# Second half of wv ahead of the late modulation weights, and the gates built two groups earlier

## What was changed

The loads of the second half of wv, and of the third wk, are issued ahead of the fifth wq, the first wo and the first late modulation weights. ScalarE splits only the first chunk of that half before group 0; the other three, and the third wk, come behind the first two exponentials of group 0. The initial matmuls that warm TensorE multiply ones and no longer zeros, two more of them wait for the third and fourth tile of x, and the dummy matmuls behind the first scale and shift and in group 0 are taken out. q's low part comes ahead of v's on VectorE, and in group 0 the rotation of q comes behind the third normalisation. The gates are now the first two of the four late parts, and are made in groups 4 and 5, at the groups' ends, in place of groups 5 and 6; the projection of k that overwrites `kv_bank` waits for VectorE's reading of the gate.

```diff
@@ -35,7 +35,7 @@
 FIRST_COLS = [slice(0, P), slice(P, HID)]
 HALVES = [slice(0, HID // 2), slice(HID // 2, HID)]
 V_HALF = KV // 2
-LATE = [2, 4, 3, 5]
+LATE = [2, 5, 4, 3]
 MOD_ADDS = KC - 1
 
 
@@ -125,7 +125,7 @@
         wmod_in, bias_in = sem("wmod_in"), [sem(f"bias_in{n}") for n in range(2)]
         w12_in, w3_in, stored = [sem(f"w12_in{n}") for n in range(2)], sem("w3_in"), [sem(f"stored{n}") for n in range(2)]
 
-        zeros_made, c_tanh_made, c_raw, c_ready = sem("zeros_made"), sem("c_tanh_made"), sem("c_raw"), sem("c_ready")
+        ones_made, c_tanh_made, c_raw, c_ready = sem("ones_made"), sem("c_tanh_made"), sem("c_raw"), sem("c_ready")
         eps_made, moments_made, root_made = sem("eps_made"), sem("moments_made"), sem("root_made")
         x_normed, x_normed_act, norm_ready, x_turned = sem("x_normed"), sem("x_normed_act"), sem("norm_ready"), sem("x_turned")
         sc_summed, sc_made, sc_read = sem("sc_summed"), sem("sc_made"), sem("sc_read")
@@ -148,7 +148,7 @@
         x4_ready, down_made, y_made = sem("x4_ready"), sem("down_made"), sem("y_made")
 
 
-        mod_sums = [gates[0], mod_column[0], mod_column[1], gates[1]]
+        mod_sums = [*gates, *mod_column]
         w12_s, w3_s = [w12_first, wv_s[RAW]], v_s[0][RAW]
         h2_s = qT[RAW][:, :, :, :].rearrange("p t h w -> p t (h w)")
         x4_s = attn[:, KV % 2, :, :]
@@ -239,18 +239,16 @@
             load_wq(2)
             load_wq(3)
             sp.dma_start(mask_sb[:, :], mask).then_inc(mask_in, 16)
-            load_wmod(0)
-            load_wv_again(0)
+            for k in range(KC):
+                load_wv_again(k)
+            load_wk(2)
             load_wq(4)
-            load_wv_again(1)
+            load_wq(5)
 
             sp.wait_ge(x_turned, KC)
             sp.wait_ge(sc_made, KC)
             load_wo(0)
-            load_wv_again(2)
-            load_wq(5)
-            load_wk(2)
-            load_wv_again(3)
+            load_wmod(0)
             load_wo(1)
             load_wo(2)
             sp.dma_start(bias[RAW][0:2, :], b12).then_inc(bias_in[0], 16)
@@ -359,6 +357,8 @@
 
                 pe.wait_ge(wk_lo, g + 1)
                 pe.wait_ge(k_roped, g)
+                if g >= V_HALF + 2:
+                    pe.wait_ge(gate_scaled, g - V_HALF - 1)
                 if g >= 3:
                     pe.wait_ge(v_lo, min(g + NT - 1, 2 * NT))
                 todo = [(k, a, b) for k in range(KC) for a, b in PARTS]
@@ -466,11 +466,13 @@
                     pe.matmul(dst[:, cols], pick[:, row, :], bias[b][:, cols], start=(b == 0), stop=False)
 
 
-            pe.wait_ge(zeros_made, 1)
+            pe.wait_ge(ones_made, 1)
             warm(3, k_cos[:, :], kv_bank)
+            for i in range(2, NT):
+                pe.wait_ge(x_in[i], 16)
+                warm(1, k_cos[:, :], kv_bank)
             pe.wait_ge(c_ready, 1)
             scale_shift(0)
-            warm(2, ones_f[:, :], kv_bank)
             pe.wait_ge(ident_in, 16)
             turn_x(0)
             warm(5, ones_f[:, :], kv_bank)
@@ -500,9 +502,6 @@
                     attend(g - 1)
                 turn_p(g, 0)
                 scores(g, 2)
-                if g >= KV - 3:
-                    pe.wait_ge(k_roped, g + 2)
-                    late_rows((0, 3)[g - (KV - 3)], kv_bank)
                 if g >= 1:
                     project_q(g + 1)
                 turn_p(g, 1)
@@ -512,22 +511,19 @@
                 else:
                     project_out(g - 1, 0)
                 turn_q(g + 1)
-                if g == 0:
-                    warm(2, ones_f[:, :], out_bank)
                 turn_p(g, 2)
-                if g == 0:
-                    warm(2, ones_f[:, :], out_bank)
                 if 1 <= g < NT:
                     project_out(g - 1, 0)
+                if V_HALF <= g < V_HALF + 2:
+                    pe.wait_ge(k_roped, g + 2)
+                    late_rows(g - V_HALF, kv_bank)
                 if g == KV - 2:
-                    pe.wait_ge(mod_read, 2)
-                    late_columns(1, kv_bank[:, 0:KC])
-                    late_columns(2, kv_bank[:, KC:2 * KC])
+                    pe.wait_ge(k_roped, KV)
+                    late_columns(2, kv_bank[:, 0:KC])
+                    late_columns(3, kv_bank[:, KC:2 * KC])
                 if g >= 1:
                     project_out(g - 1, 1)
                 turn_p(g, 3)
-                if g == 0:
-                    warm(2, ones_f[:, :], out_bank)
 
             for r in range(NT):
                 scores(KV - 1, r)
@@ -726,7 +722,7 @@
 
 
             nc.vector.memset(ones_f[:, :], 1.0)
-            nc.vector.memset(k_cos[:, :], 0.0).then_inc(zeros_made, 1)
+            nc.vector.memset(k_cos[:, :], 1.0).then_inc(ones_made, 1)
             nc.vector.memset(eps_sb[:, :], EPS).then_inc(eps_made, 1)
             for i in range(NT):
                 dve.wait_ge(x_in[i], 16)
@@ -759,9 +755,9 @@
             rotate_k(0)
             dve.wait_ge(k_roped, 1)
             nc.vector.tensor_tensor(k_cos[:, :], k_cos[:, :], k_sin[:, :], ALU.add).then_inc(k_sum, 1)
+            q_low(0)
             v_low(0)
             v_low(1)
-            q_low(0)
             dve.wait_ge(k_hi, 1)
             low(kT[1][:, 0, :], k_cos[:, :], kT[0][:, 0, :], k_lo)
             v_low(2)
@@ -773,26 +769,21 @@
                 normalise(g, 0)
                 normalise(g, 1)
                 rotate_k(g + 1)
-                if g == 0:
-                    rotate_q(1)
                 maximum(g, 2)
                 p_low(g, 0)
                 normalise(g, 2)
-                if g >= KV - 3:
-                    dve.wait_ge(mod_made, g - (KV - 3) + 1)
-                    dve.wait_ge(k_sum, g + 2)
-                    gate_first(kv_bank, gates[g - (KV - 3)])
-                if g >= 1:
-                    rotate_q(g + 1)
+                rotate_q(g + 1)
                 maximum(g, 3)
                 p_low(g, 1)
                 normalise(g, 3)
-                if g >= KV - 3:
-                    gate_last(g - (KV - 3), gates[g - (KV - 3)])
                 q_low(g + 1)
                 if g < NT:
                     v_low(NT + g)
                 p_low(g, 2)
+                if V_HALF <= g < V_HALF + 2:
+                    dve.wait_ge(mod_made, g - V_HALF + 1)
+                    dve.wait_ge(k_sum, g + 2)
+                    gate_first(kv_bank, gates[g - V_HALF])
                 if g == KV - 2:
                     dve.wait_ge(mod_made, 4)
                     nc.vector.tensor_scalar(mod[:, 1, 1, :], kv_bank[:, 0:KC], -1.0, -1.0, ALU.mult, ALU.add)
@@ -801,6 +792,8 @@
                     nc.vector.tensor_copy(pick[:, :, :],
                                           ident[0:3, 0:3].unsqueeze(2).broadcast_to([3, 3, P])).then_inc(pick_made, 1)
                 p_low(g, 3)
+                if V_HALF <= g < V_HALF + 2:
+                    gate_last(g - V_HALF, gates[g - V_HALF])
 
             g = KV - 1
             maximum(g, 0)
@@ -943,20 +936,20 @@
             modulate(3)
             wk_high(1)
             wv_high(0, 1)
-            wv_high(1, 1)
+            q_high(0)
             v_high(0)
             v_high(1)
-            q_high(0)
             k_high(0)
             v_high(2)
             v_high(3)
-            wv_high(2, 1)
-            wv_high(3, 1)
-            wk_high(2)
 
             for g in range(KV - 1):
                 exponents(g, 0)
                 exponents(g, 1)
+                if g == 0:
+                    for k in range(1, KC):
+                        wv_high(k, 1)
+                    wk_high(2)
                 if g >= 1:
                     copy_attn(g - 1)
                 p_high(g, 0)
```

## What the kernel has to compute

```python
x = [2, 512, 512], 32 query heads, 8 key/value heads of 128, float32
mod = (silu(c) @ wmod).reshape(2, 6, 1, 512)
sa, ca, ga, sb, cb, gb = mod[:, 0..5]
ga = (2 * (ga >= 0) - 1) * maximum(abs(ga), 0.25)      # gb likewise
h = layernorm(x) * (1 + ca) + sa
q, k, v = h @ wq, h @ wk, h @ wv                        # k, v repeated 4 times over the heads
q, k = rope(q), rope(k)
p = softmax(where(causal, q @ k.T / sqrt(128), -inf))
x = x + ga * ((p @ v) @ wo)
h = layernorm(x) * (1 + cb) + sb
x1, x2 = split(h @ w12.T + b12)
x = x + gb * ((silu(x1) * x2) @ w3.T + b3)
```

## The kernel as it stood

| what | before |
|---|---|
| time, median of 3 (lowest to highest) | 209.34 us (208.13 to 211.11) |
| the profiled execution, its time | 206.84 us |
| its span on the slowest core | 204.6 us (cores 201.3 to 204.6) |
| PE busy | 186.3 us (91%) |
| DVE, ACT, POOL busy | 123.0, 85.1, 58.2 us |
| mean of one wv_lo, wk_lo on POOL | 1.28, 1.29 us |
| moved from HBM | 32.71 MB |

### Its profile

How to read it: one execution, slowest core, us unless ns; L and a number is a source line. 1 busy time by engine, 2 the same in 40 slices (tenths; PEclk the granted TensorE clock), 3 DMA queues, 4 the chain that set the end, 5 groups by cost and what they waited for, 6 DMA issues and landing times.

```text
span 204.6 us, 2518 instructions; the slowest of 8 cores (201.3 to 204.6 us)
## 1 busy us (share of the span) xinstructions
PE 186.3 (91%) x822; PEld 132.2 (65%) x822; DVE 123.0 (60%) x319; ACT 85.1 (42%) x191; POOL 58.2 (28%) x47
## 2 busy tenths in 40 slices
PE   6389979967988999999999999999899899899993
PEld 2089667745567775856777585674486476588572
DVE  2364461777799764857576576866978746627113
ACT  3254744154545325464553645563633406211210
POOL 0022402242431232226624532932762300000000
PEclk9955999996999999999999999999999999999999
DMA  5999999999880100009805931999994000000001
GB/s 75 251 196 213 334 267 303 366 258 340 241 316 14 51 0 0 0 6 308 354 4 185 337 147 35 299 285 321 349 360 202 2 0 3 0 0 0 0 3 51
DMA packets 10531, 33.14 MB, mean 162 GB/s; under 512 B 1299, under 2 KB 1939, under 8 KB 9622
## 3 DMA queue, kind: packets, MB, share of 16 engines
q1 hardware_dynamic: 10518, 32.98, 51.6%
HBM read 32.71 MB, written 0.26 MB: 161 GB/s over the span
## 4 chain that ended last, share of the span: by engine, by line
PE 60%; DMA 12%; DVE 12%; issue 5%; SPq 3%; POOL 3%; ACT 3%; DVEq 0%; POOLq 0%
PE q_bank L389 8%; PE out_bank L447 8%; DMA start_sb<-wmod_sc_dram 7%; PE kv_bank L366 7%; PE o_bank L437 6%; PE s_bank L414 5%; DMA wv_raw<-wv_dram 5%; PE kv_bank L379 4%; PE s_bank L574 3%; PE t_bank L425 2%; PE s_bank L351 2%; PE t_bank L295 2%; DVE probs L695 2%; ACT probs L893 1%; POOL mod_column L1038 1%
## 5 line engine op out<-in xcount | busy, mean ns | idle before, releaser
L447 PE MATMUL out_bank<-wo,attn 128*128 128x512 f32 x56 | 26.2, 598 | 0.2 <-ACT attn L907 0.2
L389 PE MATMUL q_bank<-wq,h_own 128*128 128x512 f32 x56 | 26.3, 613 | 0.0
L852 ACT ACTIVATE pT_hi<-t_bank 128x512 fp32r<-128x512 f32 (+3 forms) x32 | 13.8, 435 | 29.8 <-PE t_bank L425 29.8
L893 ACT ACTIVATE probs<-probs,neg_max 128x512 f32<-128x512 f32 (+3 forms) x32 | 17.8, 557 | 14.6 <-DVE neg_max L687 14.6
L599 DVE TENSOR_TENSOR pT_lo<-t_bank,pT_hi 128x512 fp32r<-128x512 f32 (+3 forms) x32 | 15.3, 485 | 10.7 <-ACT pT_hi L852 10.6
L1030 POOL TENSOR_TENSOR kT_lo<-k_cos,kT_hi 128x512 fp32r<-128x512 f32 x7 | 12.1, 1734 | 28.6 <-ACT kT_hi L852 28.6
L1015 POOL TENSOR_TENSOR wv_lo<-wv_raw,wv_hi 128x512 fp32r<-128x512 f32 x8 | 10.2, 1280 | 31.9 <-ACT wv_hi L852 31.9
L389 PEld LDWEIGHTS q_bank<-wq,h_own 128*128 128x128 f32 x56 | 10.9, 200 | 11.7 <-issue 11.7
L687 DVE CUSTOM_DVE_ANT_0 probs<-s_bank,mask_sb 128x512 f32<-128x512 f32 (+3 forms) x30 | 14.4, 497 | 4.2 <-PE s_bank L414 3.7
L1026 POOL TENSOR_TENSOR k_cos<-k_cos,k_sin 128x512 f32<-128x512 f32 x7 | 9.0, 1280 | 26.3 <-DVE k_sin L643 26.3
L425 PE MATMUL t_bank<-ident,probs 128*128 128x128 f32 x80 | 14.2, 278 | 1.7 <-DVE probs L695 1.7
(11 more groups left out here) (217 smaller groups left out, 415.2 us busy)
## 6 DMA issues: line engine op xcount, KB each, us to landing
wq<-wq_dram SPq DMA_DIRECT2D x16, 512.0 KB, 10.4
wo<-wo_dram SPq DMA_DIRECT2D x16, 512.0 KB, 10.6
wmod_sb<-wmod_late_dram SPq DMA_DIRECT2D x4, 1024.0 KB, 7.4
start_sb<-wmod_sc_dram SPq DMA_DIRECT2D x4, 512.0 KB, 13.3
wv_raw<-wv_dram SPq DMA_DIRECT2D x8, 256.0 KB, 13.0
wk_raw<-wk_dram SPq DMA_DIRECT2D x8, 256.0 KB, 11.4
x_sb<-x_dram SPq DMA_DIRECT2D x4, 256.0 KB, 6.9
w_first<-w_dram SPq DMA_DIRECT2D x1, 1024.0 KB, 13.7
```

What stands on the lines that cost most here:

```text
L389: last = pe.matmul(q_bank[:, :], h_own[:, k, :], wq_s[:, (2 * g + u) % WQ_RING, k % 2, :], start=(k == 0), stop=(k == KC - 1))
L447: last = pe.matmul(out_bank[:, :], attn[:, g % 2, h, :], wo_s[:, w % WO_RING, h % 2, :], start=(g == 0 and h == 0), stop=(g == KV - 2 and ...
L852: nc.scalar.activation(dst, src, ACT.Copy).then_inc(done, 1)
L893: nc.scalar.activation(probs[t][:, :], probs[t][:, :], ACT.Exp, bias=neg_max[:, t:t + 1], scale=-1.0, accum_out=row_sum[:, t:t + 1]).then_ ...
```

## On the chip

Run time went down by 3.3%.

The changed kernel takes 202.07 us in the median of five runs (199.40 to 203.64 us), the kernel before 208.22 us beside it (207.58 to 211.11 us). The ratio is 0.967 with a 95% interval of 0.961 to 0.974: faster by 3.3%, inside the predicted range of 200.8 to 206.8 us. In some executions the cores 0 to 3, or 4 to 7, together show a lower granted clock and take longer: a ratio with an interval compares executions without that, and where too few are without it, none is given.

The account below looks back on a forecast made before the run. TensorE was taken to set the time from about 63 us, with group 0 ahead of that hanging on loads. Gains of 4.4 us there and 1.6 us from the gates sum to 6.0 us: 209.3 to 203.3 us, range 200.8 to 206.8 us.

Parts of the forecast that it names:

- The sum: Whole kernel: 4.4 us at group 0 plus 1.6 us from the gates, 6.0 us, taking 209.3 to 203.3 us.
- the second term: Groups 5 and 6: gates leave the path of q and the columns, 1.6 us counted of waits 0.8 and 1.0 us.
- the first term: Group 0: earlier exponentials let group 1's scores begin at about 58.5 us in place of 62.95 us, a 4.4 us gain.
- The clock: Group 0: part of the 4.4 us is clock, q's projection taking 4.71 us there against 3.44 us in group 1.
- the second half of wv being in early: Ahead of group 0: three chunks in before v is finished, queues nearly empty for the fourth; first exponentials at 47 us.
- GpSimd as the new limit of group 0: Group 0: four low parts at 1.28 us each, then k's sum and low part, release group 1's scores at 58.5 us.
- That the start is set by loads and the dummies change nothing: Start: it stays with the scale and shift loads, so the changed dummies alter nothing there.
- The feared loss: Group 0 at half clock without dummies, and longer warm-up delaying scale and shift: 211 us; chance of slower 0.05.

## Afterwards

### Why the prediction was right, and where its terms were off

**The gain has two causes of about the same size. ScalarE, which works in order, no longer stands behind loads ahead of the first exponential; and TensorE no longer waits around the two gates, nor loses its clock behind such a wait.** On the slowest core the first cause is the larger. There the first exponential came 10.96 us behind the turn of the first q (the transposes of q that follow the first v) before and 5.79 us after; what follows it up to group 1's scores took 11.0 us in both. Of the 7.4 us between the two profiled spans, 204.6 and 197.2 us, 5.2 us lie in that stretch, 2.1 us behind group 1's scores and 0.2 us in the start. In the medians of the eight cores it is 3.9 us ahead of group 1's scores and 3.8 us behind them. Times of whole kernels agree: with ScalarE's old order and the old load order both put back, the gates left early, the kernel took 205.63 us beside 208.50 us of the kernel before. So the rest of the change is worth 2.9 us, most of it, as the traces have it, the gates, and the two orders some 3.6 us (205.63 against 202.07 us), at least 1.3 us of which is clock that fell because the dummies of group 0 were gone. With the gates alone put back, the four cores that were read took 199.6 us in the median beside 201.0 us of the kernel before, a gain of 1.4 us only. The Trainium skill, in "PSUM — Partial Sum Buffer", section "Engine vs sequencer instructions", says that ScalarE's queue is strictly first in, first out; the trace agrees, with an exponential whose maximum was there at about 49 us and that began at 51.75 us, behind a split that had waited 2.99 us for its load.

**The sum came out better than its terms.** The forecast had 4.4 us for the first part and 1.6 us for the second, 6.0 us in sum, and named 203.3 us; measured were 202.07 us, 6.2 us less than the 208.22 us beside it. The mechanism of both terms was right. That the sum is so close is in part luck: the second term was too small in every reading, 2.1 to 3.8 us in place of 1.6 us, the first lies between the readings of 3.6 to 5.2 us, and the two profiled executions lie 7.4 us apart where the medians lie 6.2 us apart.

**The clock was no part of the first term.** The forecast put part of it down to q's projection in group 0, which took 4.71 us at a lower clock. Before, it took 4.1 to 5.3 us on the four cores whose clock had fallen (granted clock 0.66 to 0.80 from 45 to 50 us) and 3.60 us on the other four, yet from the first exponential to group 1's scores all eight took 11.0 us.

**The loads are what ScalarE waited for, but their new order was not needed.** The forecast let the gain start with the second half of wv being in early. With the old load order put back and all else as changed, the kernel took 202.05 us, ratio 0.966 with an interval of 0.950 to 0.981: no different. With ScalarE's old order put back and the loads early, the first exponential came 1.1 us later in the median of the cores. With both put back the first exponential again came up to 10.3 us behind the turn of q. Either half frees group 0, and the split behind the exponentials does it without help: in the kernel before, that reordering alone brought the stretch from the turn of q to group 1's scores to 17.3 to 18.3 us on the four cores that were read, where it was 17.8 to 22.6 us, and their median span from 201.0 to 199.1 us. This is the step of the forecast that carried the wrong weight.

**GpSimd as the new limit of group 0 was half right.** The forecast let its low parts of wv, its sum of k and its low part of k release group 1's scores. Its low parts of wv do hold v's projection for 1.3 us. But group 1's scores were released last by q's low part on VectorE, at 57.4 us; GpSimd was done with k's low part at 56.7 us. Part of that delay is VectorE's addition of q's two halves, which took 1.65 us beside GpSimd's addition for k and takes 0.69 us alone. The Trainium skill, in "GPSIMD Engine Reference", section "1. Specifications", has GpSimd's way to SBUF shared with VectorE, with contention where VectorE's instruction reads two inputs from SBUF; that addition is one, and the trace agrees with 1.65 against 0.69 us. The forecast had the scores at 58.5 us, 1.1 us late.

**The gates' move was worth more than the two waits that were counted.** The forecast took 1.6 us out of TensorE's waits of 0.8 us for q's low part in group 5 and of 1.0 us for the gate in group 6. Group by group on the slowest cores, from one group's first scores to the next one's: group 4 took 14.95 us before and 15.81 us after, as a gate's product moved in; group 5 went from 17.63 to 15.84 us, and group 6 from 18.89 to 17.73 us. Part of the difference is the waits themselves. There was a third wait, 0.5 us in group 5 on every core, where the first gate's product waited for VectorE's rotation of k; it went with the others. The three groups got 3.1 us shorter in sum on the four cores without a new wait, 0.8 us more than the three waits; what the 0.8 us are was not looked into. And a new wait of 0.7 us gave part back on the slowest core: k's projection stood until VectorE had read the second gate, and VectorE came to it late: ScalarE, again in order, had stood 1.16 us for the load of the last wk ahead of a copy that VectorE needed. What the forecast also left out is the clock. In the kernel before, four of the eight cores fell towards the lower of the two levels, 1.2 GHz, right behind the 1.0 us wait for the gate (granted clock 0.55 to 0.92 in the five microseconds from 160 us), and took 143.4 to 145.1 us from group 1's scores to the end in place of 141.8 us. With the gates put back into the changed kernel the stretch was again 141.8 us on one core and 143.5 us on three of the four that were read, against 138.8 to 140.1 us on all eight of the changed kernel. So the move is worth 1.7 to 3.1 us everywhere and 1.6 us or more on top where the clock would have fallen.

**That the start is set by loads and the dummies change nothing held.** On the slowest cores the turn of q came at 40.79 us before and 40.59 us after. With the old dummies put back the kernel took 201.08 us, ratio 0.965 with an interval of 0.955 to 0.974, no slower than the changed kernel. Whether zeros or ones are multiplied was not tried by itself, and neither was VectorE's new order in group 0.

**The feared loss did not come.** The way to a slower kernel was the lower clock for the whole of group 0, once its dummies were gone. The clock stayed full there. It is a real danger all the same: with both orders put back and no dummies in group 0, TensorE was busy 2.16 of the five microseconds from 55 us on one core, and the granted clock in the next five was 0.73. On seven of eight cores of that kernel group 1 took 19.0 to 20.3 us, where the kernel before, with its dummies, took 17.7 us on all eight. The dummies of group 0 were covering the gap that the change closes.

### What to carry to other kernels

Where an engine works in order, ask of each instruction ahead of a critical one whether its input is surely there; work whose input comes from a late load belongs behind the critical instruction, if the consumer of that work is further away than the wait. Moving the instruction was safer here than moving the load: it made the load order indifferent. Read such a gain on all cores: the slowest core showed 5.2 us of it, the median core 3.9 us. Work that is due much later, like the gates, goes to a place where the engine that waits for it has something else queued, and a short wait of TensorE is priced with the clock that may fall behind it.

### What the runs showed of the hardware that was not expected

A wait of 1.0 us, followed by sixteen products of one column, was enough to bring TensorE's clock down on some cores and not on others: on four of eight in the kernel before, at the same point of the same program. On three of them it cost 1.6 to 1.7 us, and on the fourth, where the clock stayed down about twice as long, 3.2 us. With the same sixteen products but no wait ahead of them, the changed kernel kept the full clock at that point on all eight cores. The Trainium skill, in "TensorE: Matmul & The Clock Gate", section "Part 1: The HAM clock gate (the "warmup" mystery)", says that the hardware's activity monitor runs free of the program, so that the same kernel meets it in different phases; that half of the cores fell and half did not agrees with it.

The spans of the cores lie wider apart after the change, 190.9 to 197.2 us against 201.3 to 204.6 us. Before, the cores that were through the start early waited in group 0 for late loads: their turns of q lay 4.6 us apart, from 36.8 to 41.4 us, and the three with the turn ahead of 38 us took 10.3 to 11.6 us from there to the first exponential, where four of the other five took 6.8 to 9.2 us. After, the distance is the same on seven cores and the lead is kept: the cores with the turn at 35.2 and 35.5 us end at 190.9 and 191.1 us. A core that comes late to the turn of q gains least from that: 1.0 to 1.4 us on three of those four. The slowest core before was late and had the long wait as well, 10.96 us.
